# Outputs of a tile's second chunk ahead of the transposes of the tokens two tiles on, in TensorE's program

## The chip, the cores and the metric

The kernel runs on one core of a Trainium2 chip, in one launch. The metric is the device time of an execution in microseconds (us); the median of several executions counts. TensorE (PE in the rows), VectorE (DVE), ScalarE (ACT), GpSimd (POOL) and SyncE (SP, which only issues transfers here) each run a program of their own, in the order in which it is written, and wait for each other by semaphores.

## What is computed

One sequence of 2048 tokens with 512 features passes a Mamba-2 mixer, an MLP and a feed-forward block. The mixer is where the change lies:

```python
h = res + mamba2(rmsnorm(x, ln1_w), ...)
# mamba2, per chunk of 128 tokens and head h of 4:
zxbcdt = x @ w_in.T                       # z, xs, Bs, Cs, dt
xBC = silu(conv1d(xBC) + conv_b)          # 4 taps, over tokens
dt = softplus(dt + dt_bias); a = dt * A   # cs: running sum of a in the chunk
att = (Cc @ Bc.T) * Ldec                  # Ldec = exp(cs_q - cs_k), lower triangle
Yd = att @ Xdt                            # in the chunk
S  = g * S + st                           # state from chunk to chunk
Yo = (Cc @ S) * exp(cs)                   # from the state
y  = (Yd + Yo + D * xh) * silu(z);  out = y @ w_out.T
```

After it come `rmsnorm`, `silu(gate) * up`, `down`, a layer norm, a second block of the same kind (without the first norm) and a layer norm.

## The kernel before, in words

The tokens are cut into 8 tiles of 256 (`NT1`), a tile into 2 chunks of 128 (`CPT`). Matrix products in single precision are made of three reduced ones (`three`, lines 599 to 601: high by high, low by high, high by low), so each operand is split into a high part (ScalarE copies it) and a low part (VectorE or GpSimd subtracts).

Each engine's program is written out by hand, slot by slot, a slot being one chunk of one tile. Tiles 1 to 4 are two turns of a hardware loop over two tiles; tiles 0 and 5 to 7 are written out. On TensorE `mixer_tile(i)` runs for each chunk c of tile i:

- `chunk_scores(i, c)`: two transposes of the convolved xs and B (L649, L650), the sums of the decays into two banks (L655, L656) and the scores G (L658, two matmuls in full precision). G waits for the residual sum (L1287) that empties its bank.
- `project(i + 1, c)`: half of the in-projection of the next tile (L599 to L601). Its first half waits for `hT_lo`, and after its first column block it transposes dt (L638).
- `out_project`: the out-projection of the chunk before, twelve matmuls (also L599 to L601), waiting for `att` and for the low part of y (L1280).
- for c = 1 of tiles 0 to 5, `transpose_norm(i + 2)`: eight transposes (L610) of the normed tokens `xin` of the tile two on, into two banks. It waits for `xn_ready`.
- `chunk_outputs(i, c)`: `att` by x (L666), the state by the decayed C (L670, eight), both into the bank of y, and the addition to the state (L675). It waits for `cdec` and `xw` from GpSimd and for `att`.

VectorE, in the slot of c = 1: state update and skip of the chunk before, a softplus by steps with the inverse root of the norm between them, the weighing `att` (L1294), the low part of y (L1280), six taps of the convolution (L1243), the norm of the two `xin` (L1177), the residual sum (L1287), then `low_of_norm` (L1184, which writes `hT_lo`). The next slot begins with the state update (L1262, waits for L675), then the skip (L1272), the weighing, and `softplus_start`, whose first step is dt_v (L1192, waits for the transposed dt).

ScalarE, at the end of that slot: a last pair of convolved groups (L852), a square, the load of the table of exp, then `high_of_norm` (L857, `hT_hi`); the next slot begins with the copy of the transposed xs and B (L917, `xb_tok`) and two exps. GpSimd multiplies: `ldt`, the gate of y, `cdec`, `xw` (L1716), the inputs of the next decays.

In tile 5's second slot there is weight work as well: ScalarE makes a high part (L966) before the table load, GpSimd low parts (L1607).

The lines around the change:

Of the kernel before, what the change touches and what calls it, by code (L numbers as in the profile page):

```python
# [40 lines left out]
CPT = T1 // P  # L41
# [117 lines left out]
def reached(eng, sem, value):  # L159

    if not isinstance(value, int) or value > 0:
        eng.wait_ge(sem, value)


def build(nc, x, params, ln_rows, w_in, w_out, w_gu, w_dn, out):
# [139 lines left out]
    with ctx:  # L305
# [288 lines left out]
        def _(pe):  # L594
            def three(psum, pairs, start, stop):

                n = len(pairs)
                for i, (ah, al, bh, bl) in enumerate(pairs):
                    nc.tensor.matmul(psum, ah, bh, start=start and i == 0, stop=False)  # L599
                    nc.tensor.matmul(psum, ah, bl, start=False, stop=False)  # L600
                    mm = nc.tensor.matmul(psum, al, bh, start=False, stop=stop and i == n - 1)  # L601
                return mm

            def transpose_norm(i):

                for c in range(CPT):
                    pe.wait_ge(xn_ready, i.of(CPT, c + 1))
                    reached(pe, win_evac, i.of(USES, c - 1))
                    for k in range(KT):
                        t = nc.tensor.transpose(bank[c][:, k * P:(k + 1) * P], xin[c][:, k * P:(k + 1) * P], ident[:])  # L610
                    t.then_inc(win_full, 1)

            def project(i, part, scored=0):

                if part == 0:
                    reached(pe, xb_copied, scored)
                    pe.wait_ge(win_evac, i.of(USES, CPT))
                    pe.wait_ge(hT_lo_ready, i.of(CPT, CPT))
                    reached(pe, dt_step, i.of(DT_STEPS, 1 - DT_STEPS))
                    cols = slice(COL_DT, COL_DT + H)  # L620
                    for k in range(KT):
                        pe.wait_ge(win_lo_ready, k + 1)
                        mm = three(bank[B_XB][0:H, DT_COL:DT_COL + T1],
                                   [(win_hi[:, k, cols], win_lo[:, k, cols], hT_hi[:, k, :], hT_lo[:, k, :])],
                                   k == 0, k == KT - 1)
                    mm.then_inc(dt_summed, 1)
                for m in range(PART0) if part == 0 else range(PART0, MT):
                    col = COL_XBC + m * P if m < CONV_G else COL_Z + (m - CONV_G) * P
                    if m >= 2:
                        pe.wait_ge(win_evac, i.of(USES, m + 1))  # L630
                    three(bank[m % 2][:, 0:T1],
                          [(win_hi[:, k, col:col + P], win_lo[:, k, col:col + P], hT_hi[:, k, :], hT_lo[:, k, :])
                           for k in range(KT)], True, True).then_inc(win_full, 1)
                    if m == 0:
                        pe.wait_ge(dt_copied, i.of(1, 1))
                        for c in range(CPT):
                            tok = slice(c * P, (c + 1) * P)
                            t = nc.tensor.transpose(bank[B_XB][:, DT_COL + c * P:DT_COL + (c + 1) * P],  # L638
                                                    dt_feat[:, tok], ident[:])
                        t.then_inc(dt_full, 1)  # L640

            def chunk_scores(i, c, b, last):

                tok = slice(c * P, (c + 1) * P)
                if not last:
                    pe.wait_ge(dt_step, i.next(c).of(DT_STEPS, 1))
                pe.wait_ge(xbc_ready, i.of(CONV_G, CONV_G))
                reached(pe, xb_copied, i.of(CPT, c))
                nc.tensor.transpose(bank[B_XB][:, 0:P], xbc[b][:, 0, tok], ident[:])  # L649
                nc.tensor.transpose(bank[B_XB][:, P:2 * P], xbc[b][:, 1, tok], ident[:]).then_inc(xb_full, 1)  # L650
                pe.wait_ge(at_ready, i.of(2 * CPT, 2 * c + 2))
                reached(pe, exp_done, i.of(2 * CPT, 2 * c))

                for psum, ones_in, full in ((bank[B_D], after, d_full), (bank[B_E], ones, e_full)):
                    nc.tensor.matmul(psum[:], ones_in[:], at_hi[:], start=True, stop=False)  # L655
                    nc.tensor.matmul(psum[:], ones_in[:], at_lo[:], start=False, stop=True).then_inc(full, 1)  # L656
                reached(pe, h1_ready, i.of(CPT, c - 1))
                nc.tensor.matmul(bank[B_G][:], xbc[b][:, 1, tok], xbc[b][:, 2:CONV_G, tok],  # L658
                                 start=True, stop=True).then_inc(g_full, 1)

            def chunk_outputs(i, c, b, last):

                pe.wait_ge(xb_copied, i.of(CPT, c + 1))
                pe.wait_ge(att_ready, i.of(CPT, c + 1))
                reached(pe, y_summed, i.of(CPT, c))
                nc.tensor.matmul(bank[B_Y][:], xb_tok[:, 0, :], att[:], start=True, stop=False)  # L666
                pe.wait_ge(cdec_ready, i.of(CPT, c + 1))
                pe.wait_ge(s_updated, i.of(CPT, c + 1))
                for h in range(H):
                    mm = nc.tensor.matmul(bank[B_Y][:, h * P:(h + 1) * P], state[:, h, :], cdec[:, h, :],  # L670
                                          start=False, stop=h == H - 1)
                mm.then_inc(y_full, 1)
                if not last:
                    pe.wait_ge(xw_ready, i.of(CPT, c + 1))
                    nc.tensor.matmul(bank[B_ST][:], xb_tok[:, 1, :], xw[:], start=True, stop=True).then_inc(st_full, 1)  # L675

            def out_project(i, c, scores=None):

                if scores is not None:
                    pe.wait_ge(att_ready, scores)  # L680
                pe.wait_ge(y_lo, i.of(CPT, c + 1))
                pe.wait_ge(y_hi, i.of(CPT, c + 1))
                three(bank[B_G][:], [(y_hi_b[:, h, :], y_lo_b[:, h, :], wout_hi[:, h, :], wout_lo[:, h, :])
                                     for h in range(H)], True, True).then_inc(out_full, 1)

            def before(i, c):
                return (i, c - 1) if c else (i.next(-1), CPT - 1)

            def mixer_tile(i, b, first=False, last=False, ahead=True):
                for c in range(CPT):  # L690
                    chunk_scores(i, c, b, last)
                    if not last:
                        project(i.next(), c, i.of(CPT, 1))
                    else:
                        transpose_pair(0, 2 * c)
                    if first and c == 1:
                        pe.wait_ge(wout_lo_ready, H)
                    if not (first and c == 0):
                        out_project(*before(i, c), i.of(CPT, c + 1))
                    if c == CPT - 1 and ahead:  # L700
                        transpose_norm(i.next(2))
                    chunk_outputs(i, c, b, last and c == CPT - 1)
                    if last:
                        transpose_pair(0, 2 * c + 1)

# [105 lines left out]
            project(Tile(0), 1)  # L811
            transpose_norm(Tile(1))
            mixer_tile(Tile(0), 0, first=True)
            with pe.Fori(0, (NT1 - 4) // 2) as j:
                for t in range(2):
                    mixer_tile(Tile(1 + t, j, 2), (1 + t) % 2)
            mixer_tile(Tile(NT1 - 3), (NT1 - 3) % 2)
            mixer_tile(Tile(NT1 - 2), (NT1 - 2) % 2, ahead=False)
            mixer_tile(Tile(NT1 - 1), (NT1 - 1) % 2, last=True, ahead=False)
# [1023 lines left out]
```

## Time and profile before

| | |
|---|---|
| median of 3 runs | 1177.64 us (1171.72 to 1178.81) |
| profiled execution, its own time | 1181.12 us |
| its span, first to last instruction | 1179.4 us |
| mean granted clock of TensorE | 0.964 |
| busy: TensorE, VectorE, GpSimd, ScalarE | 1062.8, 766.0, 669.7, 468.3 us |
| chain that ended last: TensorE, VectorE, issue, GpSimd | 61%, 19%, 8%, 6% |

The mixer takes the first 300 us or so of the span, the MLP and the feed-forward block the rest. A busy time tells how long an engine had an instruction running; matmuls overlap, so TensorE's busy time is above what its work alone would take. The granted clock is the share of full speed that TensorE was given: 1.0 is 2.4 GHz, 0.5 is 1.2 GHz, and a value between them is a stretch with some of each. What counts for an engine's part in the time is not its share of busy time but who waits for whom; so the rows below are waits, and starts and ends at the boundary from one tile to the next.

### The profile page before, as it was taken

To read this page: it belongs to the slowest core of one execution; us is meant where nothing else is said; L and a number is where in the kernel's file an instruction comes from. 1 tells how busy PE (TensorE), PEld (TensorE's weight loads), DVE (VectorE), ACT (ScalarE), POOL (GpSimd) and SP (SyncE) were. 2 spreads that over 40 slices of the span, in tenths; PEclk is the share of its full clock that TensorE was granted. 3 is DMA by queue.
4 is the path that set the end of the run, shared out by engine and by line. 5 is a ranking of instruction groups with operands and counts; after the bars stand their busy time and mean duration, and the time that the engine had idled before them with its cause. 6 is when DMAs were issued, how large, how long until landed. Compare 5 with 4: busy or idle time off the path is not lost.

```text
span 1179.4 us, 15422 instructions
## 1 busy us (share of the span) xinstructions
PE 1062.8 (90%) x5074; PEld 865.0 (73%) x5074; DVE 766.0 (65%) x1401; ACT 468.3 (40%) x785; POOL 669.7 (57%) x633
## 2 busy tenths in 40 slices
PE   5798988888747999989999999999999999999996
PEld 4676767676635778867887887778788778788784
DVE  6888878888864465478467555764754684764554
ACT  4555655555433233443233344422333432334320
POOL 6453546377743687653368875616777534887400
PEclk9898999999877999999999999999999999999998
DMA  4202021203020243642514436542345524244633
GB/s 180 90 28 72 28 71 44 71 27 108 27 89 36 104 161 115 219 160 81 188 54 143 152 117 212 180 152 98 106 151 187 200 89 170 72 145 164 200 103 111
DMA packets 68038, 138.83 MB, mean 118 GB/s; under 512 B 7680, under 2 KB 14080, under 8 KB 67840
## 3 DMA queue, kind: packets, MB, share of 16 engines
q1 hardware_dynamic: 67968, 137.95, 34.6%
q8 instruction: 37, 0.61, 0.2%
q14 instruction: 33, 0.27, 0.1%
HBM read 94.93 MB, written 42.99 MB: 117 GB/s over the span
## 4 chain that ended last, share of the span: by engine, by line
PE 61%; DVE 19%; issue 8%; POOL 6%; ACT 4%; DMA 1%; DVEq 0%; SPq 0%; ACTq 0%; POOLq 0%
PE bank L741 32%; PE bank L799 7%; PE bank L800 7%; PE bank L801 7%; DVE acc L1243 5%; POOL slot_lo L1607 3%; PE bank L599 1%; PE bank L601 1%; PE bank L600 1%; ACT slot_hi L966 1%; DVE y_lo_b L1280 1%; PE bank L610 1%; DVE a_lo L1374 1%; POOL hf_lo L1626 1%; PE bank L733 1%
## 5 line engine op out<-in xcount | busy, mean ns | idle before, releaser
L1607 POOL TENSOR_TENSOR slot_lo<-slot_raw,slot_hi 128x448 fp32r<-128x448 f32 x200 | 228.3, 1173 | 128.5 <-ACT slot_hi L966 128.5
L741 PE MATMUL bank<-hf_hi,slot_hi 128*128 128x512 f32 x700 | 276.6, 395 | 19.0 <-DVE hf_lo L1367 9.7
L741 PE MATMUL bank<-hf_hi,slot_lo 128*128 128x512 f32 x700 | 275.4, 393 | 0.0
L741 PE MATMUL bank<-hf_lo,slot_hi 128*128 128x512 f32 x700 | 275.2, 393 | 0.0
L741 PEld LDWEIGHTS bank<-hf_hi,slot_hi 128*128 128x128 f32 x700 | 133.3, 190 | 50.9 <-issue 10.1
L799 PE MATMUL bank<-dn_hi,a_hi 128*128 128x512 f32 x400 | 161.1, 403 | 7.7 <-DVE a_lo L1374 4.5
L1374 DVE TENSOR_TENSOR a_lo<-araw,a_hi 128x512 fp32r<-128x512 f32 x100 | 101.9, 1028 | 90.1 <-ACT a_hi L1018 89.8
L800 PE MATMUL bank<-dn_lo,a_hi 128*128 128x512 f32 x400 | 158.8, 397 | 0.0
L801 PE MATMUL bank<-dn_hi,a_lo 128*128 128x512 f32 x400 | 158.8, 397 | 0.0
L741 PEld LDWEIGHTS bank<-hf_hi,slot_lo 128*128 128x128 f32 x700 | 133.0, 190 | 28.2
L741 PEld LDWEIGHTS bank<-hf_lo,slot_hi 128*128 128x128 f32 x700 | 133.3, 190 | 27.6
L966 ACT ACTIVATE slot_hi<-slot_raw 128x1792 fp32r<-128x1792 f32 x50 | 85.1, 1701 | 147.9 <-POOL slot_raw L1591 147.9
L599 PE MATMUL bank<-hT_hi,win_hi 128*128 128x256 f32 (+1 forms) x352 | 107.9, 307 | 11.7 <-ACT zs L844 6.5
L1018 ACT ACTIVATE a_hi<-araw 128x512 fp32r<-128x512 f32 x100 | 61.9, 628 | 132.3 <-PE bank L801 124.7
L1243 DVE SCALAR_TENSOR_TENSOR acc<-u,par,acc 128x256 f32<-128x256 f32 x144 | 101.5, 770 | 2.9 <-ACT acc L841 2.9
L1613 POOL TENSOR_TENSOR dn_lo<-dn_raw,dn_hi 128x512 fp32r<-128x512 f32 x50 | 68.0, 1385 | 60.7 <-ACT dn_hi L978 60.5
L600 PE MATMUL bank<-hT_lo,win_hi 128*128 128x256 f32 (+1 forms) x352 | 100.6, 286 | 0.0
L601 PE MATMUL bank<-hT_hi,win_lo 128*128 128x256 f32 (+1 forms) x352 | 100.4, 285 | 0.0
L799 PEld LDWEIGHTS bank<-dn_hi,a_hi 128*128 128x128 f32 x400 | 76.0, 190 | 29.4 <-DVE a_lo L1374 12.4
L801 PEld LDWEIGHTS bank<-dn_hi,a_lo 128*128 128x128 f32 x400 | 75.9, 190 | 17.9
L1456 DVE TENSOR_TENSOR bank<-bank,u 128x512 f32<-128x512 f32 x50 | 35.0, 699 | 82.9 <-PE bank L741 82.9
L800 PEld LDWEIGHTS bank<-dn_lo,a_hi 128*128 128x128 f32 x400 | 76.0, 190 | 16.8
(160 smaller groups left out, 1836.2 us busy)
## 6 DMA issues: line engine op xcount, KB each, us to landing
act_scratch<-prod SPq DMA_DIRECT2D x50, 512.0 KB, 2.9
araw<-act_scratch SPq DMA_DIRECT2D x100, 256.0 KB, 2.9
slot_raw<-in_w_gu SPq DMA_DIRECT2D x50, 384.0 KB, 4.1
dn_raw<-in_w_dn SPq DMA_DIRECT2D x50, 256.0 KB, 4.5
a<-in_w_gu SPq DMA_DIRECT2D x50, 128.0 KB, 3.5
xin<-in_x SPq DMA_DIRECT2D x16, 256.0 KB, 3.1
xres<-in_x SPq DMA_DIRECT2D x16, 256.0 KB, 2.6
h_scratch<-h1b SPq DMA_DIRECT2D x16, 256.0 KB, 2.8
```

The source lines that it names most:

```text
L599: nc.tensor.matmul(psum, ah, bh, start=start and i == 0, stop=False)
L600: nc.tensor.matmul(psum, ah, bl, start=False, stop=False)
L601: mm = nc.tensor.matmul(psum, al, bh, start=False, stop=stop and i == n - 1)
L741: mm = nc.tensor.matmul(psum[:], w[slot][:, wb, k, :], h[:, xb, k, :], start=start and k == 0 and i == 0, stop=k == 1 and i == 2, skip_gro ...
L799: nc.tensor.matmul(psum[:], a_hi[a][:, tok], dn_hi[p][:], start=f == 0, stop=False)
L800: nc.tensor.matmul(psum[:], a_hi[a][:, tok], dn_lo[p][:], start=False, stop=False)
L801: mm = nc.tensor.matmul(psum[:], a_lo[a][:, tok], dn_hi[p][:], start=False, stop=f == F - 1)
L966: nc.scalar.activation(slot_hi[slot][:], slot_raw[slot][:].rearrange("p b (k m) -> p b k m", k=2), ACT.Copy).then_inc(wt_hi, 1)
L1243: V.scalar_tensor_tensor(out=acc[m][:], in0=u[:, m, k:k + T1], scalar=par[:, w:w + 1], in1=acc[m][:], op0=ALU.mult, op1=ALU.add).then_inc( ...
L1374: V.tensor_tensor(a_lo[m % STEP_BUFS][:], araw[m % RAW_BUFS][:], a_hi[m % STEP_BUFS][:].bitcast(F32), ALU.subtract).then_inc(alo_ready, 1)
L1607: G.tensor_tensor(lo[:, part], w[:, part], hi[:, part].bitcast(F32), ALU.subtract).then_inc(wt_lo, 1)
L1613: G.tensor_tensor(dn_lo[p][:], dn_raw[p][:], dn_hi[p][:].bitcast(F32), ALU.subtract).then_inc(down_lo, 1)
```

## The change

In TensorE's program the two calls at the end of a tile's second chunk change places: `chunk_outputs` of the second chunk comes first, then `transpose_norm` of the tile two on. For the first chunk nothing changes, nor for tiles 6 and 7, which have no tile two on. No other engine's program changes.

```diff
                     if not (first and c == 0):
                         out_project(*before(i, c), i.of(CPT, c + 1))
+                    chunk_outputs(i, c, b, last and c == CPT - 1)
                     if c == CPT - 1 and ahead:
                         transpose_norm(i.next(2))
-                    chunk_outputs(i, c, b, last and c == CPT - 1)
                     if last:
                         transpose_pair(0, 2 * c + 1)
```

On TensorE, inside the loop over tiles 1 to 4, the rows behind the out-projection (`wout`) of the first tile of a turn, with + what is new there:

```order
 L600 MATMUL bank<-wout_lo,y_hi_b 128x512
 L601 MATMUL bank<-wout_hi,y_lo_b 128x512
+L666 MATMUL bank<-att,xb_tok 128x512
+L670 MATMUL bank<-cdec,state 128x128 x4
+L675 MATMUL bank<-xw,xb_tok 128x512
 L607 REGISTER_ALU
 L162 REGISTER_ALU
```

The three products stand right behind the out-projection, ahead of the registers that hold what the transposes wait for. In tile 5, which is written out, the same place on TensorE, with the transposes of both halves (`xin`) and the next tile's scores (`xbc`) below:

```order
-L610 MATMUL bank<-ident,xin_124 128x128 x4
-L610 MATMUL bank<-ident,xin_125 128x128 x4
 L666 MATMUL bank<-att,xb_tok 128x512
 L670 MATMUL bank<-cdec,state 128x128 x4
 L675 MATMUL bank<-xw,xb_tok 128x512
+L610 MATMUL bank<-ident,xin_124 128x128 x4
+L610 MATMUL bank<-ident,xin_125 128x128 x4
 L649 MATMUL bank<-ident,xbc_137 128x128
 L650 MATMUL bank<-ident,xbc_137 128x128
```

The eight transposes moved from ahead of the products to behind them, and are now the last work ahead of the next tile's scores. On VectorE, whose program is the same in both kernels, the same boundary with what each row waits for (`xn_ready` is given by the first two rows, `st_full` by L675):

```order
L1177 SCALAR_TENSOR_TENSOR xin_124<-xin_124,rstd,ln_row 128x512 [waits prep_step]
L1177 SCALAR_TENSOR_TENSOR xin_125<-xin_125,rstd,ln_row 128x512
L1287 TENSOR_TENSOR h1b_186<-bank,xres_184 128x512 [waits h1_squared,xres_in0,out_full]
L1184 TENSOR_TENSOR hT_lo<-bank,hT_hi 128x4x128 [waits win_evac] x2
L1262 SCALAR_TENSOR_TENSOR state<-state,dec,bank 128x128 [waits s_updated,exp_done,st_full]
L1262 SCALAR_TENSOR_TENSOR state<-state,dec,bank 128x128 x3
```

Nothing moved here; the transposes lie between the norm and `hT_lo`, and the products of the second chunk only ahead of the state update.

## Rows read from the trace of the kernel before

**Rows 1.** Windows, the mixer: stretch, length, busy PE PEld DVE ACT POOL, clock, DMA share, GB/s.

```profile
60.00:282.00 222.00, 191.95 (x1187) 157.31 (x1186) 182.70 (x439) 124.26 (x274) 119.92 (x101) 0.96 0.16 51
```

**Rows 2.** Waits, 60 to 282 us: who waited for whom, total us, times, longest us.

```profile
PE bank L610 <- DVE xin L1177: 14.4, 5, 2.9
...
DVE state L1262 <- PE bank L675: 9.3, 5, 3.3
```

**Rows 3.** Timeline of TensorE, tile 3 to 4: start us, us, instructions, [idle before <-releaser].

```profile
185.91 0.47 PE L599 MATMUL bank<-wout_hi,y_hi_b 128*128 128x512 f32 x1 [1.61 <-issue]
...
188.52 0.39 PE L601 MATMUL bank<-wout_hi,y_lo_b 128*128 128x512 f32 x1
191.79 1.31 PE L610 MATMUL bank<-ident,xin 128*128 128x128 f32 x8 [2.88 <-DVE xin L1177]
192.94 1.02 PE L666 MATMUL bank<-att,xb_tok 128*128 128x512 f32 x2
...
195.56 0.27 PE L649 MATMUL bank<-ident,xbc 128*128 128x128 f32 x1
...
196.71 1.02 PE L658 MATMUL bank<-xbc 128*128 128x512 f32 x2
```

**Rows 4.** Timelines of GpSimd, VectorE and ScalarE at the same boundary.

```profile
180.25 1.05 POOL L1716 TENSOR_TENSOR xw<-xb_tok,ldt 128x512 f32<-128x512 f32 x1
184.78 1.03 DVE L1280 TENSOR_TENSOR y_lo_b<-ysum,y_hi_b 128x512 fp32r<-128x512 f32 x1
190.91 1.41 DVE L1177 SCALAR_TENSOR_TENSOR xin<-xin,rstd,ln_row 128x512 f32<-128x512 f32 x2
193.36 1.07 ACT L857 ACTIVATE hT_hi<-bank 128x512 fp32r<-128x512 f32 x2
193.97 1.29 DVE L1184 TENSOR_TENSOR hT_lo<-bank,hT_hi 128x512 fp32r<-128x512 f32 x2 [1.04 <-ACT hT_hi L857]
195.91 1.12 DVE L1262 SCALAR_TENSOR_TENSOR state<-state,dec,bank 128x128 f32<-128x128 f32 x4 [0.65 <-PE bank L675]
195.97 0.38 ACT L917 ACTIVATE xb_tok<-bank 128x256 f32<-128x256 f32 x1 [1.55 <-PE bank L650]
198.57 0.69 DVE L1294 TENSOR_TENSOR att<-bank,ldt 128x512 f32<-128x512 f32 x1 [0.50 <-issue]
200.79 0.17 DVE L1192 TENSOR_TENSOR dt_v<-bank,par 128x8 f32<-128x8 f32 x1 [1.53 <-PE bank L638]
```

**Rows 5.** Timelines of VectorE and TensorE, the boundaries behind tiles 1, 2, 4, 5.

```profile
114.63 1.29 DVE L1184 TENSOR_TENSOR hT_lo<-bank,hT_hi 128x512 fp32r<-128x512 f32 x2 [1.04 <-ACT hT_hi L857]
120.02 1.02 PE L658 MATMUL bank<-xbc 128*128 128x512 f32 x2
154.97 1.29 DVE L1184 TENSOR_TENSOR hT_lo<-bank,hT_hi 128x512 fp32r<-128x512 f32 x2 [1.04 <-ACT hT_hi L857]
159.01 1.02 PE L658 MATMUL bank<-xbc 128*128 128x512 f32 x2
231.67 1.29 DVE L1184 TENSOR_TENSOR hT_lo<-bank,hT_hi 128x512 fp32r<-128x512 f32 x2 [1.04 <-ACT hT_hi L857]
236.06 1.02 PE L658 MATMUL bank<-xbc 128*128 128x512 f32 x2
273.72 1.29 DVE L1184 TENSOR_TENSOR hT_lo<-bank,hT_hi 128x512 fp32r<-128x512 f32 x2 [2.65 <-ACT hT_hi L857]
274.78 1.02 PE L658 MATMUL bank<-xbc 128*128 128x512 f32 x2
```

**Rows 6.** Timeline of TensorE behind tile 0: the out-projection, first and last, and the transposes.

```profile
70.15 0.47 PE L599 MATMUL bank<-wout_hi,y_hi_b 128*128 128x512 f32 x1 [2.40 <-DVE y_lo_b L1280]
...
74.33 0.40 PE L601 MATMUL bank<-wout_hi,y_lo_b 128*128 128x512 f32 x1
74.76 1.32 PE L610 MATMUL bank<-ident,xin 128*128 128x128 f32 x8
```

**Rows 7.** Windows, a stretch behind tile 1, columns as in rows 1.

```profile
114.00:116.00 2.00, 2.00 (x5) 0.97 (x5) 1.29 (x2) 1.08 (x3) 0.00 (x0) 0.50 0.75 246
```

## The prediction, as made ahead of the run

> **What bounds the kernel now.** I read the windows first. From 60 to 282 us the mixer runs its tiles, and neither TensorE (192.0 of 222 us busy) nor VectorE (182.7) is full [rows 1]: the two wait for each other in turn. The list of waits of the same stretch says where: TensorE waits at L610, the turning of the normed tokens, for the norm on VectorE (14.4 us in 5 waits), and VectorE waits for TensorE at the state update L1262 (9.3 us in 5) [rows 2], and at dt_v L1192, behind the projection's start (1.53 us at one boundary [rows 4]).
>
> Next I read the timelines around the boundary between tiles 3 and 4, where the clock is full. On TensorE [rows 3] the last product of the out-projection ends at 188.91 (188.52 + 0.39), then nothing runs for 2.88 us. The eight transposes run from 191.79 to 193.10, the outputs of the second chunk from 192.94 to 195.56 (the next start), the scores of the next tile from 195.56 until their last product G (L658) ends at 197.73. Only then does the projection of the next tile start. On the other engines [rows 4] the second xin is normed at 192.32 (190.91 + 1.41), ScalarE copies hT_hi from 193.36 without having waited for the transposes (no wait stands at its row; the first four transposes were through by 192.5), and VectorE ends hT_lo, the projection's other input, at 195.26. So the projection's input is there at 195.26 and TensorE comes to it at 197.73: **2.47 us late**. The next thing VectorE needs of the projection, dt_v, comes at 200.79, which is 3.06 after G's end.
>
> Call H the end of hT_lo and E the end of G. At the other boundaries [rows 5]: H = 115.92, E = 121.04 (tile 1); 156.26 and 160.03 (tile 2); 232.96 and 237.08 (tile 4); 275.01 and 275.80 (tile 5). From an E to the H of the next tile it takes 35.22 us (121.04 to 156.26), 35.23 (160.03 to 195.26) and 35.23 (197.73 to 232.96), so the tile in between is one fixed chain. It pays E − H on top at each boundary: 5.12, 3.77, 2.47, 4.12, 0.79 us.
>
> **The change part by part.** No instruction is added or removed, and only TensorE's order moves: two matmuls L666, eight L670 and two L675 go ahead of eight transposes L610, at tiles 0 to 5.
>
> Can the outputs run earlier? Their last input from GpSimd, xw, ends at 181.30 [rows 4], and att was waited for already by the out-projection ahead of them. So from 188.91 they run at once: 192.94 to 195.56 is 2.62 us, which ends at about 191.5. The wait of 2.88 us covers them; with no cover (transposes already due) they would push the transposes back by 2.62.
>
> Do the transposes run later? They are released by the norm and started at 191.79; 191.5 lies ahead by 0.25 us. So hT_hi and hT_lo stay where they are, and H with them. If they slip a little, ScalarE still begins hT_hi only at 193.36, about 0.9 us after the first four transposes end.
>
> When does G end? After the second xin at 192.32 and four transposes (half of 1.31) TensorE is at 193.1; the scores take 197.73 − 195.56 = 2.17; it is at the projection at 195.3, the moment of H. What is late next is therefore hT_lo itself. A TensorE that waits pays for its start: y_lo ends at 185.81 and the first product starts at 185.91, with 0.47 against 0.39 for later ones [rows 3, 4]. With the first product of the projection not overlapped by G, I take 0.34 us (bounds 0.1 and 0.6). So the new E counts as H + 0.34.
>
> Do the others keep up? Updating the state no longer waits 0.65 and starts at 195.2, add_skip follows 1.04 later and ends near 197.3. The weighing (L1294) needs ldt: from ScalarE's copy of xb at 195.97 to L1294 at 198.57 it was 2.60 us; that copy can now follow hT_hi (end 194.43), giving 197.0. It ends near 198.0, and dt_v is due at H + 0.34 + 3.06 = 198.66. So VectorE is there first, and the whole gain at E passes on.
>
> The gains are E − H − 0.34: **tile 1 4.78, tile 2 3.43, tile 3 2.13, tile 4 3.78, tile 5 0.45, together 14.57 us**. Tile 5 has little, because hT_lo waits 2.65 us for hT_hi there [rows 5], behind another copy of ScalarE's. Tile 0 counts as nothing: its out-projection ran from 70.15 to 74.73, 4.58 us instead of 3.0 (at the lower clock), and nothing was left of the wait [rows 6]; there is no gap to fill, and TensorE's work to the end of G stays as long. Bounds there: 0 to 2.13, as at tile 3.
>
> Behind tile 5 nothing changes order, and what follows is released by the mixer's results, so the shift passes to the end. The profiled execution took 1181.12 us: 1181.12 − 14.57 = 1166.55. It lies 3.48 above the median of 1177.64, so by the median it would be 1163.07.
>
> How much of the 14.57 is typical? At tile 1 the outputs ran at a granted clock of 0.50, the lower of the two levels (1.2 GHz) [rows 7]; tiles 2 and 4, by their E − H, had a piece of that too, tile 3 none. If all four boundaries were like tile 3, the sum is 4 × 2.13 + 0.45 = 8.97. So 5.60 of the 14.57 come from slow stretches behind the wait, which the profiled execution, slower than the others shown, may have had more of.
>
> The Trainium skill's page "TensorE: Matmul & The Clock Gate", Part 1, says that the count of slow matmuls in one kernel varies from run to run (6, 11 or 14 at its start). This trace agrees within one execution (three like boundaries slow, one not); by that rule the sum of another execution would be anything between 8.97 and 14.57, by the rows of this one 14.57.
>
> I take the middle between 1166.55 and 1163.07, **1164.8**.
>
> **The rivals.**
>
> A, the forecast: the outputs fill the wait, the projection starts at H. For it: xw early, H unmoved, the constant 35.23. Gain 9 (8.97) to 17 (14.57 and 2.13 at tile 0), 13 in the middle: 1160.6 to 1168.6 by the median. Chance 0.68.
>
> B, slow scores. The order leaves TensorE with 1.6 us of wait ahead of the out-projection [rows 3], the outputs, and then only transposes until the scores. If the clock falls there, transposes and scores take double: the last four transposes 1.3 instead of 0.65 and the scores 4.34 instead of 2.17, so E comes 2.8 later, less the 0.3 already counted, 2.5 us a boundary. At two of four boundaries 5 us are lost, which leaves 4.0 to 9.6: 1168 to 1173.7 by the median. For it: the clock fell at tile 0 after a wait of 2.40 us [rows 6]. Against it: after the 1.61 us wait at tile 3 it did not, and the long gap goes. Chance 0.15.
>
> C, no gain: the change does not do what it says, because the transposes come so late that hT_lo moves back by as much as the outputs take. It needs out-projections as late as tile 0's at every boundary. Then TensorE is busy from out-projection to G in both orders and E stays: 1177.6 by the median, 1181.1 by the profiled execution. Against it: five boundaries had 14.4 us of wait, about 2.9 each [rows 2]. Chance 0.08.
>
> D, slower. Place: out-projection and outputs at tiles 1 to 4. A slow out-projection (4.58 instead of 3.0, +1.58) was hidden by the 2.88 wait. Now the outputs stand between it and the transposes: at the lower clock they take 5.24, so from 185.91 the outputs end at 195.73, the transposes at 197.0, the scores at 199.2 against E = 197.73, a loss of 1.5. It decides from the point where the pair takes over 8.3 us together (185.91 to 194.2). At four boundaries that makes 6 us, 1183.6 by the median. For it speaks tile 0 alone, and TensorE runs more, not less, in the new order. Chance 0.05. The remaining 0.04 is anything else.
>
> **How the numbers follow.** The likeliest is A at 1164.8. The range for 8 in 10 takes in A and B (0.83), with room below for executions as much under the median as the fastest shown: 1157 to 1174. About 1% is what a measurement of this kernel can tell from no change: 1165.9 and 1189.4 here. A lies on both sides: it passes 1% from a gain of 11.8 us on, which is (17 − 11.8) / 8 = 0.65 of its span, so 0.44 of its 0.68 fall to faster and 0.24 to within. With 0.01 of the unnamed rest faster has 0.45. B, C, A's 0.24 and 0.02 of the rest make 0.49 within 1%. D and 0.01 make 0.06.
>
> **What would show it.** In the profile of the changed kernel L666 should start within 0.1 us of the out-projection's end and L610 should follow after about 0.3 us of wait, at tiles 1 to 4; the state update L1262 should follow hT_lo with no wait; E − H should be 0.3 to 0.6; an H should come 35.6 us after the last one; dt_v 3.4 after H. The granted clock should hold 1.0 across the boundary. The forecast is wrong if H comes later relative to the second xin than 2.94 us (195.26 − 192.32), if G still ends 2 us or more after H, or if the time from E to the next H grows beyond 35.23.

## The result and the profile after

| | before | after |
|---|---|---|
| median of 8 runs, us | 1177.3 (1171.72 to 1179.98) | 1167.1 (1163.03 to 1169.44) |
| ratio, 95% interval | | 0.9918 (0.9901 to 0.9935) |
| profiled execution, its own time and span | 1181.12, 1179.4 | 1168.0, 1166.2 |
| mean granted clock | 0.964 | 0.967 |

The changed kernel is 10.2 us (0.8%) faster: within 1%, inside the range, 2.3 us above the forecast of 1164.8. Between the two profiled executions the gain is 13.1 us, where the sum had 14.57.

The mixer's windows of the changed kernel, and the waits in them (who waited for whom, total us, times, longest us):

```profile
60.00:282.00 222.00, 197.16 (x1223) 160.99 (x1222) 197.17 (x455) 128.98 (x284) 128.81 (x108) 0.98 0.18 58
```

```profile
PE bank L658 <- DVE h1b L1287: 12.5, 6, 3.0
...
POOL ysum L1686 <- DVE ysum L1272: 4.0, 5, 0.8
DVE dt_v L1192 <- PE bank L638: 3.7, 6, 0.9
...
PE bank L610 <- DVE xin L1177: 1.1, 4, 0.3
```

The wait of TensorE at L610 fell from 14.4 to 1.1 us, and the wait of VectorE at the state update L1262, 9.3 us in [rows 2], is gone. In the same 222 us TensorE and VectorE are busy longer (191.95 and 182.70 in [rows 1]), VectorE in part because single instructions take longer, as is shown below. TensorE now waits longer at L658, for VectorE's residual sum in the middle of a tile: 12.5 us, where the kernel before has 5.0. One line is new: GpSimd's gate of y (L1686, ysum times zs) waits for VectorE's skip L1272, 0.8 us a tile. It will turn out to matter.

The timelines around the boundary of tiles 3 and 4 answer to [rows 3, 4]. TensorE, from the out-projection's first product to the projection's:

```profile
179.63 0.47 PE L599 MATMUL bank<-wout_hi,y_hi_b 128*128 128x512 f32 x1 [1.62 <-issue]
...
182.46 1.02 PE L666 MATMUL bank<-att,xb_tok 128*128 128x512 f32 x2
...
185.52 1.31 PE L610 MATMUL bank<-ident,xin 128*128 128x128 f32 x8 [0.28 <-DVE xin L1177]
...
187.81 1.02 PE L658 MATMUL bank<-xbc 128*128 128x512 f32 x2
189.08 0.28 PE L599 MATMUL bank<-hT_hi,win_hi 128*4 128x256 f32 x1 [0.25 <-DVE hT_lo L1184]
```

VectorE and GpSimd, from the low part of the norm to the conv's taps (L1243):

```profile
187.69 1.29 DVE L1184 TENSOR_TENSOR hT_lo<-bank,hT_hi 128x512 fp32r<-128x512 f32 x2 [1.05 <-ACT hT_hi L857]
188.90 1.12 DVE L1262 SCALAR_TENSOR_TENSOR state<-state,dec,bank 128x128 f32<-128x128 f32 x4
189.93 1.12 DVE L1272 SCALAR_TENSOR_TENSOR ysum<-xbc,par,bank 128x128 f32<-128x128 f32 x4
...
192.34 0.17 DVE L1192 TENSOR_TENSOR dt_v<-bank,par 128x8 f32<-128x8 f32 x1 [0.69 <-PE bank L638]
...
195.24 0.99 DVE L1280 TENSOR_TENSOR y_lo_b<-ysum,y_hi_b 128x512 fp32r<-128x512 f32 x1 [1.47 <-ACT y_hi_b L912]
196.15 5.44 DVE L1243 SCALAR_TENSOR_TENSOR acc<-u,par,acc 128x256 f32<-128x256 f32 x7
```

```profile
189.07 1.30 POOL L1705 TENSOR_TENSOR ldt<-ldt,mdt 128x512 f32<-128x512 f32 x1 [6.04 <-ACT ldt L922]
191.13 1.29 POOL L1686 TENSOR_TENSOR ysum<-ysum,zs 128x512 f32<-128x512 f32 x1 [0.76 <-DVE ysum L1272]
...
194.65 1.04 POOL L1676 TENSOR_TENSOR at_hi<-tri,das_hi 128x512 fp32r<-128x512 f32 x1
195.65 1.49 POOL L1676 TENSOR_TENSOR at_lo<-tri,das_lo 128x512 fp32r<-128x512 f32 x1
197.09 1.22 POOL L1679 TENSOR_TENSOR mdt<-tri,dts 128x512 f32<-128x512 f32 x1
198.28 1.46 POOL L1691 TENSOR_TENSOR xres<-xres,h1b 128x512 f32<-128x512 f32 x1
```

TensorE does what was forecast: L666 behind the out-projection with no gap, transposes after 0.28 us of wait, the projection as soon as hT_lo is there (H = 188.98). Now the same starts for all tiles. H and dt_v are read from such rows of both kernels:

| tile | dt_v − H before | after | from dt_v to the next H, before | after | dt_v earlier by |
|---|---|---|---|---|---|
| 0 | 6.05 | 3.53 | 32.16 | 32.98 | 0.70 |
| 1 | 8.25 | 3.29 | 32.09 | 33.14 | 4.84 |
| 2 | 6.81 | 3.30 | 32.19 | 33.21 | 7.30 |
| 3 | 5.53 | 3.36 | 32.17 | 33.06 | 8.45 |
| 4 | 7.25 | 3.39 | 34.80 | 35.34 | 11.42 |
| 5 | 3.82 | 3.41 | | | 11.29 |

The column dt_v − H is the forecast's 3.40 to within 0.13. The pair beside it is not: from dt_v to the next H the changed kernel takes 0.82, 1.05, 1.02, 0.89 and 0.54 us longer, **4.32 us in all that the tile gives back**. The last 1.9 us of the 13.2 between the spans come behind tile 5, and what brought them isn't shown: from dt_v at tile 5 to the end of the span it takes 900.6 us before and 898.7 after, and 894.8 to 898.8 in the profiled executions of e4 to e7, which differ from the two kernels only ahead of that boundary. So the stretch behind differs by more than 1.9 us between executions.

What grew can be read from single rows. Before, the seven taps behind y_lo took less, and GpSimd's products stood earlier beside them (dt_v at 200.79 in [rows 4]):

```profile
203.70 0.84 DVE L1280 TENSOR_TENSOR y_lo_b<-ysum,y_hi_b 128x512 fp32r<-128x512 f32 x1 [1.61 <-ACT y_hi_b L912]
204.46 4.67 DVE L1243 SCALAR_TENSOR_TENSOR acc<-u,par,acc 128x256 f32<-128x256 f32 x7
```

```profile
201.95 1.04 POOL L1676 TENSOR_TENSOR at_hi<-tri,das_hi 128x512 fp32r<-128x512 f32 x1
...
205.40 1.47 POOL L1691 TENSOR_TENSOR xres<-xres,h1b 128x512 f32<-128x512 f32 x1
```

The taps grew by 0.77 us (4.67 to 5.44) and y_lo by 0.15 (0.84 to 0.99): 0.92 together, where 0.89 is to be explained at this tile. GpSimd's chain (ldt, gate, cdec, xw, at_hi, at_lo, mdt, doubling of the residual L1691) moved against dt_v: at_hi from 1.16 to 2.31 us behind it, the doubling's end from 6.08 to 7.40. Of the 1.15 us of at_hi, 0.32 is a later ldt (3.59 us ahead of dt_v before, 3.27 after) and 0.76 the gate's wait. Single taps of the changed kernel behind tile 1, where GpSimd's doubling ends at 126.79 (7.46 us behind dt_v):

```profile
123.21 1.25 DVE L1243 SCALAR_TENSOR_TENSOR acc<-u,par,acc 128x256 f32<-128x256 f32 x1
124.39 1.26 DVE L1243 SCALAR_TENSOR_TENSOR acc<-u,par,acc 128x256 f32<-128x256 f32 x1
125.57 1.50 DVE L1243 SCALAR_TENSOR_TENSOR acc<-u,par,acc 128x256 f32<-128x256 f32 x1
...
128.18 0.47 DVE L1243 SCALAR_TENSOR_TENSOR acc<-u,par,acc 128x256 f32<-128x256 f32 x1
```

One instruction of one shape takes 1.25 to 1.50 us beside a product of GpSimd's and 0.47 without one. The Trainium skill's page "SBUF — State Buffer", section "Who interferes with whom", says that a VectorE instruction with two SBUF inputs contends with a GpSimd instruction that reads SBUF, and that one with at most one SBUF input does not (outside VectorE's two-port modes). The trace agrees: the tap reads u and acc from SBUF and slows, and the state update L1262, which reads one operand from a bank, took 1.12 us with ldt running beside it (189.07 to 190.37) and 1.12 before, without [rows 4]. That such contention is why is the page's account; the runs show the price.

### The profile page after: what moved, and what is told of

Its sections match the earlier page's. It is cut to its first block, busy times and chain, and to the rows that moved or that the text cites. A ratio compares the mean times of both kernels' runs of the same rounds, so it can differ in the third digit from the quotient of the medians.

```text
span 1166.2 us, 15422 instructions
## 1 busy us (share of the span) xinstructions
PE 1061.7 (91%) x5074; PEld 865.2 (74%) x5074; DVE 767.8 (66%) x1401; ACT 467.6 (40%) x785; POOL 671.4 (58%) x633
## 4 chain that ended last, share of the span: by engine, by line
PE 59%; DVE 19%; issue 9%; POOL 6%; ACT 5%; DMA 2%; SPq 0%; DVEq 0%; ACTq 0%; POOLq 0%
PE bank L741 33%; PE bank L799 6%; PE bank L801 6%; PE bank L800 6%; DVE acc L1243 5%; POOL slot_lo L1607 3%; PE bank L599 2%; PE bank L601 2%; PE bank L600 1%; ACT slot_hi L966 1%; DVE a_lo L1374 1%; DVE y_lo_b L1280 1%; DVE xf L1343 1%; POOL hf_lo L1626 1%; DVE hf_lo L1367 1%
## 5 line engine op out<-in xcount | busy, mean ns | idle before, releaser
L1243 DVE SCALAR_TENSOR_TENSOR acc<-u,par,acc 128x256 f32<-128x256 f32 x144 | 104.6, 791 | 3.9 <-ACT acc L841 3.8
```

The source lines that it names most:

```text
L1243: V.scalar_tensor_tensor(out=acc[m][:], in0=u[:, m, k:k + T1], scalar=par[:, w:w + 1], in1=acc[m][:], op0=ALU.mult, op1=ALU.add).then_inc( ...
```

## The experiments

The theory that they test, P: the 4.3 us are taps that run beside GpSimd's products, because GpSimd's chain now starts later against dt_v. The rest of the gain is the order, and the clock that holds through the boundary. The rivals are in the expectations.

**e1 and e2: GpSimd's products beside the taps cut short**, in the kernel before (e1) and in the changed one (e2). The same edit in both, here without at's lines, which are cut like mdt's:

```diff
-                G.tensor_tensor(mdt[:], over_heads(tri[:]), over_queries(dts[b][:, c * H:(c + 1) * H]),
+                G.tensor_tensor(mdt[:, :, 0:n], tri[:, 0:n].unsqueeze(1).to_broadcast([P, H, n]),
+                                dts[b][:, c * H:(c + 1) * H].unsqueeze(2).to_broadcast([P, H, n]),
...
-                G.tensor_tensor(xres[c][:], xres[c][:], h1b[c][:], ALU.add).then_inc(xh_ready, 1)
+                n = DM if c else 2
+                G.tensor_tensor(xres[c][:, 0:n], xres[c][:, 0:n], h1b[c][:, 0:n], ALU.add).then_inc(xh_ready, 1)
...
-                        decay_inputs(i, c + 1, b)
+                        decay_inputs(i, c + 1, b, 2)
```

> The kernel before, with GpSimd's four products that lie beside the first convolution taps of a slot 0 (the two inputs of the decays, mdt, the doubling of the residual) cut from 512 elements to 8 or 2 in a partition; the rest of those tiles keeps old values, so the outputs are not the reference's. Theory P: a tap on VectorE takes 1.2 to 1.5 us beside one of these products and 0.40 without. Two taps of a tile were slow before, so the stretch from dt_v to the next hT_lo falls from 32.1 to about 30.3 us and the time by 11 to 14 us, to 1163 to 1167. Rival T (the taps are slow for TensorE's or ScalarE's sake): the stretch stays at 32.1 and the time within 2 us of before.

> The changed kernel with the same cut. Theory P: the 0.95 us a tile by which the stretch from dt_v to the next hT_lo grew with the change (32.1 to 33.1) is GpSimd's work lying further into the taps; without that work both kernels have the same stretch of about 30.3, and this one is 13 to 16 us faster than the kernel before with the cut (1148 to 1153), against 10 us without the cut. Rival T: it stays 10 us faster than the cut kernel before, and its stretch stays about 1 us longer.

Measured: e1 1162.27 us, ratio to before 0.9895 (0.9868 to 0.9921), 0.7 us below what was expected; e2 1148.13 us, 0.9762 (0.9736 to 0.9789), as expected. With the products cut, the change is worth 14.1 us instead of 10.2. From dt_v to the next H it takes 30.20, 30.20, 30.19, 30.19, 32.65 us in e1 and 30.21, 30.21, 30.20, 30.20, 33.45 in e2: equal at four tiles of five, where the uncut kernels differ by 0.8 to 1.1. The y_lo and taps of e2 at tile 4:

```profile
183.98 0.69 DVE L1280 TENSOR_TENSOR y_lo_b<-ysum,y_hi_b 128x512 fp32r<-128x512 f32 x1 [1.44 <-ACT y_hi_b L912]
184.59 2.86 DVE L1243 SCALAR_TENSOR_TENSOR acc<-u,par,acc 128x256 f32<-128x256 f32 x7
```

```profile
182.39 1.06 POOL L1719 TENSOR_TENSOR xw<-xb_tok,ldt 128x512 f32<-128x512 f32 x1
183.41 0.20 POOL L1676 TENSOR_TENSOR at_hi<-tri,das_hi 128x8 fp32r<-128x8 f32 x1
183.57 0.20 POOL L1676 TENSOR_TENSOR at_lo<-tri,das_lo 128x8 fp32r<-128x8 f32 x1
183.74 0.20 POOL L1680 TENSOR_TENSOR mdt<-tri,dts 128x8 f32<-128x8 f32 x1
```

The chain is through as y_lo starts. Seven taps fall from 5.44 to 2.86, y_lo from 0.99 to 0.69: 2.88 us, against 2.86 by which the tile became shorter (33.06 to 30.20). So what the change lengthened is accounted for behind tiles 0 to 3: 3.78 of the 4.32 us are this contention, and the old kernel paid it too (4.67 against 2.86). Behind tile 4 the stretch stays longer with the cut as well, by 0.80 us (33.45 against 32.65). There GpSimd's products for the weights (L1586 to L1591), which stay whole in e1 and e2, lie beside the taps in both; whether they make up the 0.54 us of that tile was not tried.

**e3: the state update back in front.** VectorE's update of the second chunk's state goes ahead of hT_lo, so that skip and gate come earlier again.

```diff
                 if not start:
-                    update_state(prev, pc)
+                    if c:
+                        update_state(prev, pc)
                     add_skip(prev, pc, pb)
...
                 if c == CPT - 1 and ahead:
+                    update_state(i, c)
                     low_of_norm(i.next(2))
```

> The changed kernel, and on VectorE the state update of the second chunk moved ahead of hT_lo, into the 1.05 us that VectorE waits there for hT_hi. Theory P: the skip ends 1.0 us earlier, GpSimd's gate of y no longer waits 0.77 us for it, its chain of products ends 0.8 us earlier against the taps, and a tile gets 0.5 to 0.8 us shorter: 1163 to 1165. Rival T: the taps stay as slow, the time stays at 1167 within 1 us. If hT_lo is pushed back by the update (1.1 us into a wait of 1.05) by more than 0.2 us a tile, it is slower than the changed kernel.

Measured: 1168.77 us, ratio 0.9930 (0.9907 to 0.9953), no better than the change alone, where 1163 to 1165 was expected. In the tile it did what P says: the gate waits no more, at_hi comes 1.3 to 1.5 us behind dt_v at the boundaries of tiles 0, 1, 3 and 4, and from dt_v to the next H it takes 32.25, 32.38, 33.43, 32.49, 35.16 us. But two boundaries lost it again. VectorE behind tile 2, where the loop over pairs of tiles begins its second turn:

```profile
147.81 1.29 DVE L1184 TENSOR_TENSOR hT_lo<-bank,hT_hi 128x512 fp32r<-128x512 f32 x2
152.71 1.12 DVE L1272 SCALAR_TENSOR_TENSOR ysum<-xbc,par,bank 128x128 f32<-128x128 f32 x4 [3.62 <-issue]
```

VectorE stood for 3.62 us with nothing that the profile shows to wait for, and dt_v came 5.25 behind H there. Behind tile 5 it came 4.98 behind H: TensorE, which had waited 2.03 us for ScalarE's xb_tok, ran the start of that projection at the lower clock, as the window shows.

```profile
264.00:266.00 2.00, 2.00 (x11) 1.73 (x10) 0.69 (x1) 0.38 (x1) 2.00 (x3) 0.51 0.00 0
```

What brought either of the two about was not tried. The profiled execution, with both losses, took 1165.69 us, 3.1 below the median; what the four executions of 1168.7 to 1169.8 lost beyond that isn't shown. So it stays open whether this order could pay.

**e4: only the products for y ahead of the transposes**, L675 (the state's) behind them:

```diff
+                if not late_state:
+                    chunk_state(i, c, last)
...
-                    chunk_outputs(i, c, b, last and c == CPT - 1)
-                    if c == CPT - 1 and ahead:
+                    behind = c == CPT - 1 and ahead
+                    chunk_outputs(i, c, b, last and c == CPT - 1, behind)
+                    if behind:
                         transpose_norm(i.next(2))
+                        chunk_state(i, c, False)
```

> The changed kernel, but only the two products into y stand ahead of the transposes; the addition to the state (L675, 0.86 us) stands behind them again. Theory: what the change gives is TensorE's time ahead of the next tile's projection, so G ends 0.75 to 0.86 us later at four or five boundaries: 1170 to 1171.5. Rival S (the gain is the state update that no longer waits for L675): L675 then still ends about 1 us before hT_lo, the update does not wait, and the whole gain stays: 1167 within 1 us.

Measured: 1165.95 us, ratio 0.9906 (0.9882 to 0.9930): not to be told from the change itself, where 1170 or more was expected. By the time alone this is what rival S forecast. The rows speak for TensorE, which behaved as the theory says; its rows at tiles 3 to 4 (L679 is L675 there):

```profile
186.25 1.31 PE L610 MATMUL bank<-ident,xin 128*128 128x128 f32 x8 [1.16 <-DVE xin L1183]
187.40 1.02 PE L679 MATMUL bank<-xw,xb_tok 128*128 128x512 f32 x2
...
189.41 1.02 PE L658 MATMUL bank<-xbc 128*128 128x512 f32 x2
```

G ends 0.71 us behind H (190.43 against 189.72) instead of 0.15 ahead of it, and dt_v comes 3.75 to 3.85 behind H at tiles 1 to 4, about 0.5 later:

```profile
193.56 0.17 DVE L1198 TENSOR_TENSOR dt_v<-bank,par 128x8 f32<-128x8 f32 x1 [1.18 <-PE bank L638]
```

VectorE waits 1.18 us there for TensorE (0.69 in the changed kernel), although its state update waits for nothing: what counts at the boundary is when TensorE is through, and not the state update of rival S. But the tile gives most of it back: 32.90, 32.88 and 32.79 us from dt_v to the next H behind tiles 1 to 3, 0.2 to 0.3 shorter (0.7 shorter behind tile 0, 0.2 longer behind tile 4), since at_hi stands 1.8 to 1.9 behind dt_v instead of 2.3 to 2.5. Here the seven taps take 4.67 us instead of 5.44, y_lo 1.50 instead of 0.99:

```profile
196.46 1.50 DVE L1286 TENSOR_TENSOR y_lo_b<-ysum,y_hi_b 128x512 fp32r<-128x512 f32 x1 [1.96 <-ACT y_hi_b L918]
197.88 4.67 DVE L1249 SCALAR_TENSOR_TENSOR acc<-u,par,acc 128x256 f32<-128x256 f32 x7
```

A later dt_v is partly paid by less contention: that the expectation had not reckoned with. In the profiled execution dt_v of tile 5 is still 1.64 us later than in the changed kernel (269.18 against 267.54); the time as a whole can't tell that from nothing.

**e5: the wait of the kernel before filled with idle matmuls.** The order stays as it was; ten 128x512 products into a free bank stand ahead of the transposes.

```diff
                     if c == CPT - 1 and ahead:
+                        if not first:
+                            pe.wait_ge(exp_done, i.of(2 * CPT, 2 * CPT))
+                        for _ in range(0 if first else 10):
+                            nc.tensor.matmul(bank[B_D][:], ones[:], wout_hi[:, 0, :], start=True, stop=True)
                         transpose_norm(i.next(2))
```

> The kernel before, with ten matmuls of 128x512 put into the wait ahead of the transposes at tiles 1 to 5 (2.3 us into 2.88; their results go into the bank of the decay sums, are overwritten and used by nobody). The order is that of before. Theory C: the wait lets the granted clock fall, and a filled wait keeps it at 1.0 past the boundary, so E - H is 2.47 us at each of tiles 1 to 4, and the time falls by the slow stretches that an execution of before has, 3 to 6 us: 1171 to 1174. What is left to the changed kernel is its order alone. Rival: the clock falls there for another reason; E - H still goes up to 4 or 5 us, and the time stays at 1177 within 1.5 us.

Measured: 1171.32 us, ratio 0.9943 (0.9927 to 0.9960), 6.6 us below the kernel before. TensorE behind tile 1, and the window that answers to [rows 7]:

```profile
109.86 2.50 PE L704 MATMUL bank<-wout_hi,ones 128*128 128x512 f32 x10
112.94 1.31 PE L610 MATMUL bank<-ident,xin 128*128 128x128 f32 x8 [0.58 <-DVE xin L1181]
114.09 1.02 PE L666 MATMUL bank<-att,xb_tok 128*128 128x512 f32 x2
```

```profile
114.00:116.00 2.00, 2.00 (x14) 1.52 (x13) 0.95 (x3) 1.56 (x4) 0.00 (x0) 1.00 0.82 227
```

The granted clock is 1.00 where it was 0.50, the other of the two levels (2.4 and 1.2 GHz), and E − H is 2.47, 2.46, 2.46 and 2.45 us at tiles 1 to 4: each boundary is now like tile 3's. Work that computes nothing gains 6.6 us. By the interval the gain is 4.7 to 8.6 us. What the order alone adds is the step from here to the changed kernel, 1171.3 to 1167.1, some 4 us; by the ratios it is 3, and their intervals touch (0.9901 to 0.9935 against 0.9927 to 0.9960). At dt_v of tile 5 the two profiled executions are 6.2 us apart (273.76 and 267.54).

**e6: the doublings moved away from the taps.** In the changed kernel GpSimd's doubling of the first chunk's residual goes to the start of the second slot, that of the second chunk behind the norm of the tokens two tiles on.

```diff
+                if ahead and c:
+                    pool.wait_ge(h1_ready, i.of(CPT))
+                    double_residual(i.next(-1), 0)
...
-                if not first:
+                if ahead and c:
+                    pool.wait_ge(xn_ready, i.next(2).of(CPT, CPT))
+                if not first and (c or not ahead):
                     double_residual(i.next(-1), c)
```

> The changed kernel, and on GpSimd the two doublings of the residual moved away from the convolution's taps, at tiles 1 to 5: the one of chunk 0 from the end of slot 0 to the beginning of slot 1, the one of chunk 1 behind the norm of the tokens two tiles on, where VectorE reads banks. Theory P (a tap is slow beside a GpSimd product): one tap less is slow in each slot, the stretch from dt_v to the next hT_lo falls from 33.1 to 31.0 to 31.6 us, and the time by 7 to 11 us, to 1156 to 1160. Rival T: the taps stay as they are and the time stays at 1167 within 1.5 us.

Measured: **1157.15 us**, ratio to before 0.9801 (0.9779 to 0.9824), 10 us below the changed kernel and the fastest of all that compute the whole. VectorE and GpSimd at tile 4:

```profile
190.16 4.42 DVE L1243 SCALAR_TENSOR_TENSOR acc<-u,par,acc 128x256 f32<-128x256 f32 x7
...
197.59 1.11 DVE L1262 SCALAR_TENSOR_TENSOR state<-state,dec,bank 128x128 f32<-128x128 f32 x4
...
208.87 4.02 DVE L1243 SCALAR_TENSOR_TENSOR acc<-u,par,acc 128x256 f32<-128x256 f32 x6
```

```profile
191.11 1.22 POOL L1679 TENSOR_TENSOR mdt<-tri,dts 128x512 f32<-128x512 f32 x1
197.75 1.27 POOL L1691 TENSOR_TENSOR xres<-xres,h1b 128x512 f32<-128x512 f32 x1 [5.43 <-DVE h1b L1287]
```

The six taps of the second chunk took 5.05 us in the changed kernel:

```profile
215.87 5.05 DVE L1243 SCALAR_TENSOR_TENSOR acc<-u,par,acc 128x256 f32<-128x256 f32 x6
```

Seven taps save 1.02 us, six save 1.03: 2.05 together, against the 1.98 by which the tile became shorter (33.06 to 31.08). The doubling itself takes 1.27 instead of 1.46, and the state update beside it, which reads a bank, still 1.11. Over the five tiles the way from dt_v to the next H falls by 9.8 us, the time by 10.0.

**e7: the change at tiles 1 to 4 alone** (`early` is set in the loop over these tiles only).

```diff
-                    chunk_outputs(i, c, b, last and c == CPT - 1)
+                    if early:
+                        chunk_outputs(i, c, b, last and c == CPT - 1)
                     if c == CPT - 1 and ahead:
                         transpose_norm(i.next(2))
+                    if not early:
+                        chunk_outputs(i, c, b, last and c == CPT - 1)
```

> The change at tiles 1 to 4 alone; tiles 0 and 5 keep the old order. By the prediction tile 0 gives nothing and tile 5 0.45 us, so the time is that of the changed kernel, 1167 to 1168. If tile 0 gives more (its out-projection not always at the lower clock), up to 2 us are lost: 1169.

Measured: 1168.02 us, ratio 0.9909 (0.9889 to 0.9930), the changed kernel's time to within 1 us. By the medians tiles 0 and 5 bring nothing that can be measured. But the six executions fall into two groups, 1165.1 to 1166.3 and 1169.7 to 1170.9 us, and the profile, of the slowest, shows a loss at both tiles: dt_v comes 6.05 and 5.49 us behind H, where the changed kernel has 3.53 and 3.41, and at tile 5 it is 2.76 us later than there, of the 2.9 between the two profiled executions. At tile 5 TensorE had waited 2.49 us ahead of the transposes, and from 261 to 263 us, in the outputs, the granted clock was 0.50. So what the two tiles are worth differs between executions; that this makes the two groups isn't shown.

## Why the prediction came out as it did

- **Outputs in the wait, transposes and H unmoved: right at tiles 1 to 4.** L666 follows the out-projection at once, L610 waits 0.28 us where 0.3 was expected, and H comes 2.94 us behind the second xin (188.98 − 186.04), as before.
- **The projection counted from H + 0.34, dt_v at H + 3.40: right.** G ends between 0.16 us ahead of H and 0.23 behind it at tiles 1 to 4, and the projection's first product starts 0.10 behind H in the rows above, so the 0.34 holds as what dt_v pays and not as its start. dt_v − H is 3.29 to 3.41 at tiles 1 to 5. The gains by boundary, read as the fall of dt_v − H, are 4.96, 3.51, 2.17, 3.86 and 0.41 us, 14.91 together, against 4.78, 3.43, 2.13, 3.78 and 0.45, 14.57.
- **"So the tile in between is one fixed chain": wrong.** This is the step that failed, by a sign that the prediction itself had named. At tiles 1 to 4 H came 36.42 to 36.51 us after the last one, not 35.6; counted from its E, H + 0.34, that is 36.08 to 36.17 us, above the 35.23. The three equal values, 35.22, 35.23 and 35.23, came from one order, in which GpSimd's chain stood in one place against dt_v. The step "Do the others keep up?" looked at VectorE and ScalarE and left out that the gate of y waits for the skip. With hT_lo no longer early against dt_v the skip is not either, ldt starts 0.32 us later, the gate waits 0.76, and the products slide onto the taps. Price: 0.82 to 1.05 us behind tiles 0 to 3, 3.78 together (e1 and e2), and 0.54 behind tile 4, where the cause stays open.
- **Tile 0 counted as nothing, bounds 0 to 2.13: inside.** dt_v gained only 0.70 there, though dt_v − H fell by 2.52, because H itself slid by 1.82. By the medians of e7 tiles 0 and 5 are worth less than 1 us, in its profiled execution 2.8.
- **5.60 of the 14.57 from slow stretches: right.** Filling the wait alone is worth 6.6 us (e5, 4.7 to 8.6 by the interval), and from dt_v at tile 0 to dt_v at tile 5 the profiled execution of e5 is 5.56 us shorter than that of the kernel before. At tile 1 of the changed kernel the clock holds:

```profile
114.00:116.00 2.00, 1.89 (x7) 0.89 (x6) 1.25 (x3) 1.96 (x6) 0.00 (x0) 1.00 0.81 241
```

- **The sum:** 14.91, less 4.32 given back, and 0.70 at tile 0, make the 11.29 us of the table; with 1.9 behind tile 5, the 13.2 between the spans. By medians the change is worth 10.2 us, of which e5 puts some 6.6 to the clock and leaves 3 to 4 to the order. The order's 8.97 thus lost about half, as 8.97 less 4.32 says. That the forecast came within 2.3 us is in part luck: the 4.32 was not foreseen, 0.70 at tile 0 and the unexplained 1.9 behind tile 5 stand against it, and the middle that it took between 1166.55 and 1163.07 happened to leave room for the rest.
- **The rivals.** B, slow scores: they ran at the full clock. C: H did not move back at tiles 1 to 4; at tile 0, where the out-projection was slow in both kernels, it did, by 1.82 us. D: no out-projection was slow at tiles 1 to 4. What took the place of the old wait was none of them; it hid in longer instructions, of which a list of waits shows only what follows: 0.8 us a tile at L1686, and TensorE's longer wait for VectorE at L658.

## What to carry to other kernels

An interval that is the same in every tile is fixed only as long as everything beside it keeps its place: when an edit moves one engine's phase, ask which of the others' instructions now overlap, since an overlap can lengthen an instruction without any wait. Here it was worth 10 us to put GpSimd's SBUF products beside VectorE work that reads a bank, and not beside VectorE work with two SBUF operands (e6). A gap on TensorE can cost clock behind it on top of its own length (6.6 us here, though behind tile 3 nothing): fill it with due work; idle matmuls show how much of the cost is clock.

## What the runs showed of the hardware that was not expected

- A 128x256 scalar_tensor_tensor with both tensors in SBUF took 0.47 us alone and 1.25 to 1.50 beside GpSimd's products, and GpSimd lost too: at_lo 1.49 against 1.04 in the kernel before, where it ended ahead of the taps, the doubling 1.46 against 1.27.
- Small instructions pay as much. The 128x2 steps of the norm in the changed kernel took 1.20 us and more with a product of GpSimd's running, and the same step (L1152) 0.16 with none:

```profile
208.00 1.22 DVE L1149 TENSOR_SCALAR rstd<-var 128x2 int32<-128x2 int32 x1
...
209.25 1.20 DVE L1152 SCALAR_TENSOR_TENSOR tmp<-var,rstd 128x2 f32<-128x2 f32 x1
...
211.71 0.16 DVE L1152 SCALAR_TENSOR_TENSOR tmp<-var,rstd 128x2 f32<-128x2 f32 x1
```

  The first two end at 209.22 and 210.45, the products beside them (the gate and cdec) at 209.19 and 210.44. L1149 reads a single tensor and took 0.17 us at 6.15 us, with GpSimd idle; so it is not only instructions with two tensors that pay. Whether it runs in a two-port mode no run here shows.

- At a turn of the hardware loop VectorE stood 3.62 us without a visible reason in e3, where in the changed kernel dt_v came its usual 3.30 us behind H. It wasn't pursued.
